# A four-block graph network on eight cores: first loads in pieces, a first projection in four products, and other unread products in the waits of the end

**Trace summary.** The page is one execution under the profiler, slowest core; times in us unless marked ns, Lnnn a source line. Parts: engine busy times, 40 slices in busy tenths (PEclk is TensorE's granted clock), DMA queues, the critical chain, the costliest instruction groups (busy, mean ns, idle before and its releaser), DMA issues.

```text
span 213.3 us, 4982 instructions; the slowest of 8 cores (210.5 to 213.3 us)
## 1 busy us (share of the span) xinstructions
PE 194.5 (91%) x1726; PEld 119.4 (56%) x1729; DVE 171.1 (80%) x401; ACT 157.2 (74%) x338; POOL 99.1 (46%) x115
## 2 busy tenths in 40 slices
PE   7789999999999999899979998999998999899571
PEld 2266567766877565465345544544555566677450
DVE  0189999999999997879889998999999987746311
ACT  2126488599968999599968887989795799866521
POOL 6000682937941859623558422325212153485721
PEclk9999999999999999999999999999999999999965
DMA  5717814000000006220222342225200200011100
GB/s 91 206 73 175 306 36 150 20 5 3 5 0 5 0 10 91 52 51 0 52 51 52 65 82 49 49 49 101 43 6 2 52 0 2 0 52 49 49 25 26
DMA packets 20807, 11.40 MB, mean 53 GB/s; under 512 B 17328, under 2 KB 17968, under 8 KB 20784
## 3 DMA queue, kind: packets, MB, share of 16 engines
q1 hardware_dynamic: 20784, 11.09, 22.0%
HBM read 5.85 MB, written 1.05 MB: 32 GB/s over the span
## 4 chain that ended last, share of the span: by engine, by line
DVE 23%; PE 13%; ACT 8%; DMA 7%; issue 5%; POOL 2%; POOLq 0%; DVEq 0%; ACTq 0%; SPq 0%
DMA hn<-h 7%; PE bank L1420 4%; PE bank L1206 4%; DVE bank L1093 3%; DVE bank L1107 3%; DVE hn L1085 2%; DVE hT L1113 2%; DVE kept L1099 2%; DVE x L1122 2%; PE bank L1412 2%; DVE stats L1026 2%; DVE agg L1078 2%; POOL h L672 2%; ACT squares L773 1%; ACT hn L836 1%
## 5 line engine op out<-in xcount | busy, mean ns | idle before, releaser
L1325 PE MATMUL bank<-h,w_hh 128*128 128x512 f16 x180 | 45.4, 379 | 1.1 <-DVE x L1122 0.8
L1325 PE MATMUL bank<-agg,w_in 128*128 128x512 f16 x180 | 45.2, 379 | 0.0
L672 POOL TENSOR_TENSOR h<-hT,h 128x512 f16<-128x512 f32 x20 | 23.2, 1159 | 43.4 <-ACT h L805 43.3
L667 POOL TENSOR_TENSOR e<-e,adj_eps 128x512 f32<-128x512 f32 x16 | 20.4, 1300 | 23.7 <-ACT adj_eps L710 22.2
L615 POOL TENSOR_TENSOR rstd<-var_eps,power 128x2 f32<-128x2 f32 (+1 forms) x23 | 19.4, 842 | 22.3 <-DVE var_eps L1031 21.5
L1325 PEld LDWEIGHTS bank<-h,w_hh 128*128 128x128 f16 x180 | 16.7, 98 | 19.5 <-DVE x L1122 1.0
L1325 PEld LDWEIGHTS bank<-agg,w_in 128*128 128x128 f16 x180 | 16.7, 98 | 17.9 <-issue 1.4
L975 DVE TENSOR_REDUCE maxima<-bank 128x4 f32<-128x512 f32 x32 | 20.4, 685 | 1.0 <-PE bank L1261 0.9
L823 ACT ACTIVATE t_r<-bank,b_half,half_unscale 128x512 f32<-128x512 f32 x20 | 15.5, 783 | 2.7 <-PE bank L1325 2.6
L836 ACT ACTIVATE hn<-bank,w_gru 128x512 f32<-128x512 f32 x20 | 13.5, 682 | 5.2 <-DVE bank L1093 5.2
L817 ACT ACTIVATE bank<-bank,b_half,half_unscale 128x512 f32<-128x512 f32 x20 | 14.8, 750 | 3.1 <-PE bank L1325 3.0
(11 more groups left out here) (130 smaller groups left out, 408.8 us busy)
## 6 DMA issues: line engine op xcount, KB each, us to landing
xT<-in_x_T SPq DMA_DIRECT2D x4, 256.0 KB, 4.2
x<-in_x SPq DMA_DIRECT2D x4, 256.0 KB, 6.3
adjT<-in_adj_T SPq DMA_DIRECT2D x4, 256.0 KB, 7.4
adj<-in_adj SPq DMA_DIRECT2D x4, 256.0 KB, 5.6
out<-x SPq DMA_DIRECT2D x3, 256.0 KB, 2.5
w_tail<-in_tail SPq DMA_DIRECT2D x1, 457.5 KB, 6.2
w_gru<-in_gru SPq DMA_DIRECT2D x1, 387.0 KB, 9.4
w_l<-in_L_weight_T SPq DMA_DIRECT2D x1, 320.0 KB, 7.3
```

The lines of the kernel that those rows point to most:

```text
L667: pool.tensor_tensor(ev, ev, adj_eps[t % PAIR][:], ALU.mult).then_inc(prob_sb[1].sem, 1)
L672: pool.tensor_tensor(h16[t % LANES][:, 1, cols], hT[t][:, cols], h16[t % LANES][:, 0, cols], ALU.subtract).then_inc(hlo_sb[t], 1)
L1325: ins = pe.matmul(dst[:, 0:CW], w(a)[:, cols], state(b), start=(start and n == 0), stop=(stop and n == 2))
```

**Timings so far.**

| | before |
|---|---|
| time, median of 3 runs | 214.29 us (213.97 to 215.98) |
| the profiled execution's own time | 215.81 us |
| span of its slowest core (core 0) | 213.3 us |
| spans of the eight cores | 210.5 to 213.3 us |
| TensorE matmuls, busy | 194.5 us, 91% |
| VectorE, busy | 171.1 us, 80% |
| ScalarE, busy | 157.2 us, 74% |
| GpSimd, busy | 99.1 us, 46% |
| DMA queue of the kernel | 11.09 MB, 22.0% of 16 engines |

**Computes.**

```python
# block 0: attention with 8 heads of 16, log(adj + 1e-6) added to the scores
scores = einsum('bhqd,bhkd->bhqk', q, k) / sqrt(16) + log(adj + 1e-6)
x = norm(x + (softmax(scores) @ v) @ Wo.T + bo)
# block 1: five steps of a gated recurrent unit
for l in range(5):
    agg = einsum('bij,bid->bjd', adj != 0, h @ weight[l])
    h = gru(agg, h)
x = norm(x + h)
# block 2: (D^-1/2 adj D^-1/2) (x @ W.T + b);  block 3: two dense layers with relu on (1 + eps) x + adj @ x
x = norm(x + dad @ (x @ W.T + b))
x = norm(x + relu(((1 + eps) * x + adj @ x) @ W1 + b1) @ W2 + b2)
```

**Change tried.** The load of `xT` of group 0 is cut into two halves of two graphs each, and the load of the first `w_qk` into its query columns and its key columns, each with a semaphore of its own. SyncE issues them behind the weights of the second four heads. The first two projections (queries, keys; 512 columns each) become four products of 256 columns: queries and keys on the first half, then queries and keys on the second half. The unread products go from (12, 2, 5, 1, 3, 1) to (8, 2, 1, 2, 2, 2, 2, 4, 2, 2): 8 at the start, none in the middle, and 19 from the last recurrent step on, where there were 10. The lists of all engines and of the banks are ordered anew throughout; the number of other pieces and what they do stay.

```diff
-WARM_UPS = (12, 2, 5, 1, 3, 1,)
+WARM_UPS = (8, 2, 1, 2, 2, 2, 2, 4, 2, 2,)
...
     "sync": """
-        load_turned:0 load_qk_weights:0.1 load_qk_weights:0 load_attention_weights:0 load_turned:1 load_tail_weights:0
-        load_group:0 load_turned:2 load_adj:0 load_gru_weights:0 load_adj:1 load_group:1 load_group:3 load_adj:2
...
+        load_qk_weights:0.1 load_second_half:0 load_first_half:0 load_first_keys:0 load_first_queries:0
+        load_attention_weights:0 load_turned:1 load_tail_weights:0 load_group:0 load_turned:2 load_gru_weights:0
+        load_adj:0 load_group:1 load_adj:1 load_group:2 load_group:3 load_adj:2 load_turned:3 turn_state:0.1
...
     "tensor": """
-        warm_up:0 project:0.0 project:0.1 project:0.2 query_rows:0.0 project:0.3 project_values:0 turn_maxima:0.0
...
-        first_dense:1 turn_last:3.1 first_dense:1.1 last_sums:2 last_dense:1 turn_second:3 first_dense:2
-        second_dense:3 first_dense:2.1 second_sums:3 last_dense:2 turn_second:3.1 warm_up:0.4 second_dense:3.1
-        last_sums:3 first_dense:3 second_sums:3.1 first_dense:3.1 last_dense:3 last_sums:3.1 first_dense:3.2
-        first_dense:3.3 last_dense:3.1 warm_up:0.5
+        warm_up:0 project_first:0 project:0.2 query_rows:0.0 project:0.3 project_values:0 query_rows:0.1
...
+        hidden_n:2.4 hidden_r:2.4 warm_up:0.1 input_r:2.4 turn_second:0 turn_last:1 second_dense:0 warm_up:0.2
+        warm_up:0.3 hidden_z:2.4 input_z:2.4 input_n:2.4 second_sums:0 hidden_r:3.4 hidden_z:3.4 warm_up:0.4
...
+        last_dense:0 last_sums:1 turn_last:3 warm_up:0.5 first_dense:1 turn_last:3.1 first_dense:1.1 last_sums:2
+        last_dense:1 turn_second:3 first_dense:2 second_dense:3 first_dense:2.1 second_sums:3 warm_up:0.6 last_dense:2
+        turn_second:3.1 second_dense:3.1 last_sums:3 first_dense:3 second_sums:3.1 first_dense:3.1 last_dense:3
+        warm_up:0.7 warm_up:0.8 last_sums:3.1 first_dense:3.2 first_dense:3.3 last_dense:3.1 warm_up:0.9
...
+            def load_first_half(t, _):
+                sp.dma_start(by_graph(xT[0][:])[:, 0:G // 2], xT_dram[:, 0:G // 2, :]).then_inc(first_half_loaded, 16)
+
+            def load_second_half(t, _):
+                sp.dma_start(by_graph(xT[0][:])[:, G // 2:G], xT_dram[:, G // 2:G, :]).then_inc(xT_loaded[0].sem, 16)
+
+            def load_first_queries(t, _):
+                sp.dma_start(w_qk[0][:, 0:P], t_in["qk"][:, 0:P]).then_inc(wqk_loaded[0], 16)
+
+            def load_first_keys(t, _):
+                sp.dma_start(w_qk[0][:, P:2 * P], t_in["qk"][:, P:2 * P]).then_inc(first_keys_loaded, 16)
...
+            def project_first(t, _):
+
+                both = [take("qk", 0, 0), take("qk", 0, 1)]
+                pe.wait_ge(first_half_loaded, 16)
+                for half in range(2):
+                    cols = slice(half * W // 2, (half + 1) * W // 2)
+                    if half:
+                        pe.wait_ge(xT_loaded[0].sem, xT_loaded[0].after(0))
+                    for which, loaded in enumerate((wqk_loaded[0], first_keys_loaded)):
+                        if not half:
+                            pe.wait_ge(loaded, 16)
+                        ins = pe.matmul(both[which][:, cols], w_qk[0][:, which * P:(which + 1) * P], xT[0][:, cols], start=True,
+                                        stop=True)
+                        if half:
+                            ins.then_inc(qk_ps.sem, 1)
```

More of the change, by code:

```diff
@@ L55 @@
+        turn_state:2.4 turn_state:3.4 store:0 store:1 store:2 store:3 store:3.1
     """,
     "gpsimd": """
[L57 to L65, removed]
@@ L71 @@
-        inverse_deviation:1.3 last_norm:1 inverse_deviation:3.2 inverse_deviation:2.3 last_norm:2 last_residual:3
-        inverse_deviation:3.6 inverse_deviation:3.3 last_residual:3.1 inverse_deviation:3.7
+        make_blank:0 make_consts:0 make_one_rows:0 make_blank:0.1 first_residual:0 weigh_in_place:0.0
+        weigh_in_place:0.1 without_diagonal:0 first_residual:1 weigh_in_place:0.2 weigh_in_place:0.3 first_residual:2
+        weigh_in_place:1.0 without_diagonal:1 weigh_in_place:1.1 weigh_in_place:1.2 inverse_root_degree:0
@@ new lines @@
+        weigh_in_place:1.3 inverse_deviation:0 inverse_deviation:0.4 without_diagonal:2 weigh_in_place:2.0
+        weigh_in_place:2.1 weigh_in_place:2.2 inverse_root_degree:1 weigh_in_place:2.3 state_low:0.0
+        inverse_deviation:1 inverse_deviation:1.4 inverse_deviation:2 state_low:1.0 inverse_deviation:2.4
+        inverse_root_degree:2 weigh_in_place:3.0 weigh_in_place:3.1 state_low:2.0 state_low:0.1 weigh_in_place:3.2
+        weigh_in_place:3.3 state_low:1.1 first_residual:3 state_low:2.1 inverse_deviation:3 inverse_deviation:3.4
@@ new lines @@
+        state_low:0.2 with_own_state:0 state_low:3.0 with_own_state:1 state_low:1.2 state_low:3.1 state_low:2.2
+        scale_rows:0 without_diagonal:3 state_low:0.3 state_low:1.3 state_low:3.2 scale_rows:1 state_low:2.3
+        state_low:0.4 with_own_state:2 scale_rows:2 state_low:1.4 state_low:3.3 state_low:2.4 inverse_root_degree:3
+        with_own_state:3 scale_rows:3 inverse_deviation:0.1 state_low:3.4 inverse_deviation:1.1 inverse_deviation:0.2
+        inverse_deviation:2.1 last_residual:0 inverse_deviation:1.2 inverse_deviation:2.2 inverse_deviation:3.1
@@ L73 @@
+        inverse_deviation:0.3 last_residual:1 last_norm:0 last_residual:2 inverse_deviation:3.5 inverse_deviation:1.3
+        last_norm:1 inverse_deviation:3.2 inverse_deviation:2.3 last_norm:2 last_residual:3 inverse_deviation:3.6
+        inverse_deviation:3.3 last_residual:3.1 inverse_deviation:3.7
     """,
     "scalar": """
-        queries:0.0 queries:0.1 values:0 exps:0.0 exps:0.1 queries:1.0 keys:1.0 queries:1.1 exps:0.2 exps:0.3
-        raise_adj:0 keys:1.1 queries:2.0 heads_out:0.0 exps:0.4 exps:0.5 exps:0.6 input_weights:0 keys:2.0
@@ new lines @@
+        input_weights:0.1 exps:0.7 input_weights:0.2 input_weights:0.3 raise_adj:1 exps:1.0 exps:1.1 exps:1.2
+        input_weights:0.4 exps:1.3 values:1 heads_out:0.1 exps:1.4 exps:1.5 exps:1.6 raise_adj:2 exps:1.7 attended:0
+        attended:0.1 keys:2.1 queries:2.1 queries:3.0 high_weights:0 keys:3.0 norm0:0 queries:3.1 first_rows_high:0
+        norm0:0.1 heads_out:1.0 values:2 exps:2.0 exps:2.1 exps:2.2 heads_out:1.1 exps:2.3 exps:2.4 exps:2.5 exps:2.6
+        first_rows_high:0.1 first_state:0 first_state:0.1 exps:2.7 attended:1 keys:3.1 state_high:0 raise_adj:3
@@ new lines @@
+        attended:1.1 heads_out:2.0 heads_out:2.1 values:3 sums_high:0 norm0:1 attended:2 first_rows_high:1
+        attended:2.1 norm0:1.1 hidden_half:0 first_state:1 first_state:1.1 first_rows_high:1.1 reset_gate:0
+        state_high:1 norm0:2 update_gate:0 first_rows_high:2 sums_high:1 exps:3.0 exps:3.1 exps:3.2 norm0:2.1 exps:3.3
+        candidate:0 hidden_half:1 first_state:2 first_state:2.1 first_rows_high:2.1 state_high:2 reset_gate:1
+        state_high:0.1 heads_out:3.0 update_gate:1 candidate:1 exps:3.4 exps:3.5 sums_high:2 exps:3.6 exps:3.7
@@ new lines @@
+        hidden_half:2 reset_gate:2 state_high:1.1 update_gate:2 sums_high:0.1 candidate:2 heads_out:3.1
+        hidden_half:0.1 reset_gate:0.1 update_gate:0.1 attended:3 state_high:2.1 attended:3.1 sums_high:1.1
+        candidate:0.1 hidden_half:1.1 reset_gate:1.1 norm0:3 first_rows_high:3 state_high:0.2 norm0:3.1 sums_high:2.1
+        first_state:3 first_state:3.1 first_rows_high:3.1 update_gate:1.1 state_high:3 candidate:1.1 hidden_half:2.1
+        sums_high:3 reset_gate:2.1 state_high:1.2 update_gate:2.1 hidden_half:3 reset_gate:3 sums_high:0.2
@@ new lines @@
+        candidate:2.1 update_gate:3 candidate:3 hidden_half:0.2 reset_gate:0.2 state_high:3.1 sums_high:1.2
+        state_high:2.2 hidden_half:1.2 update_gate:0.2 candidate:0.2 reset_gate:1.2 update_gate:1.2 state_high:0.3
+        sums_high:3.1 candidate:1.2 hidden_half:3.1 sums_high:2.2 reset_gate:3.1 state_high:1.3 update_gate:3.1
+        hidden_half:2.2 candidate:3.1 reset_gate:2.2 state_high:3.2 sums_high:0.3 update_gate:2.2 candidate:2.2
+        sums_high:1.3 hidden_half:0.3 reset_gate:0.3 state_high:2.3 update_gate:0.3 hidden_half:1.3 candidate:0.3
@@ new lines @@
+        reset_gate:1.3 sums_high:3.2 state_high:0.4 update_gate:1.3 candidate:1.3 hidden_half:3.2 sums_high:2.3
+        reset_gate:3.2 update_gate:3.2 state_high:1.4 candidate:3.2 hidden_half:2.3 reset_gate:2.3 sums_high:0.4
+        state_high:3.3 update_gate:2.3 candidate:2.3 hidden_half:0.4 reset_gate:0.4 sums_high:1.4 update_gate:0.4
+        state_high:2.4 candidate:0.4 hidden_half:1.4 sums_high:3.3 reset_gate:1.4 update_gate:1.4 hidden_half:3.3
+        reset_gate:3.3 candidate:1.4 update_gate:3.3 sums_high:2.4 norm1:0 norm1:0.1 candidate:3.3 second_turned:0
@@ L105 @@
+        hidden_half:2.4 state_high:3.4 reset_gate:2.4 update_gate:2.4 candidate:2.4 norm1:1 norm1:1.1 sums_high:3.4
+        squared:0.2 second_turned:1 hidden_half:3.4 reset_gate:3.4 update_gate:3.4 norm2:0 norm2:0.1 norm1:2 norm1:2.1
```

(95 more changed lines are left out.)

138 lines of the change are left out of this document (14 added, 124 removed).

**Effect.** Run time went down by 1.0%.

The changed kernel took 213.0 us (median of 20 runs, 210.88 to 215.59), the kernel before 214.62 us (median of 20 runs beside it, 213.56 to 217.22). The ratio is 0.990, 95% interval 0.9874 to 0.9927: about 1% faster, 2 us. Medians are over all executions; the ratios and their intervals leave out those that lie over 1.5% above the fastest of the same kernel or in which half of the chip ran at a lower clock.

What follows compares the result with a forecast made beforehand. The prediction took TensorE, nearly always busy between the two ends, to keep an earlier start: 214.3 - 1.2 (start) - 1.2 (end) = 211.9 us, with 0.2 us taken back for the reordered middle: 212.1 us, range 210.5 to 214.2 us.

Steps and rivals of the forecast that it cites:

- The start: Start of TensorE: eight unread products in place of twelve let the first product start at 5.3 us, about 1.2 us earlier.
- The middle: Between both ends of the span: TensorE is nearly always busy, and the reordered lists cost 0.2 us.
- The end: Last half of the last group: six unread products fill the 1.04 us gap and hold the clock, counted as 1.2 us.
- a way to a slower kernel: Start, end and middle: eight products too few, end ones only delay, more waits, 215.0 us; slower by over 1% 0.09.

**Why the total came out right and its parts did not.**

The forecast was 212.1 us in a range of 210.5 to 214.2 us, and the kernel took 213.0 us. Three terms made it up. The term for the end held in its mechanism; those for the start and for the middle missed by some 3 and by 3.8 us, in opposite directions, so that the total came out near by luck.

The start, forecast 1.2 us earlier: wrong. The forecast held that the twelve unread products, which ended at 6.5 us, were all that kept the first projection back, that eight would end at 4.9 us, and that five loads in place of three would let it start at 5.3 us. On the core whose timeline the forecast had read the last of these loads landed at 5.2 us, in time. On another core of the same execution of the kernel before, the first weights landed 6.0 us after their issue and the first projection started only at 7.76 us, so loads could be late there already. In the changed kernel three things went otherwise. First, the unread products start later, at 2.18 us and not at 1.53 us, because VectorE's new list makes another tile ahead of the one they read; eight end at 5.8 us. Second, and this is the larger part, the loads that the first product needs are issued third to fifth. On some cores they land late (going by the spans, in nearly every execution): in the profiled one the first half of the rows landed 7.1 us after its issue on core 5 and 2.7 us on core 1. The first projection then started at 9.3 us. Third, it ran at half the pace. Over the eight cores the first scores came 1.7 us later in the mean, and 5.1 us later on the slowest. With the loads whole and the rest as changed the kernel took 210.57 us, 2.4 us less than the changed kernel. With the five loads kept and only put in the order of use it took 210.52 us, so what costs is the order of issue.

The middle, forecast 0.2 us slower: wrong, and this is the main cause of the measured outcome. The new order of the lists makes the kernel faster. With whole loads, twelve products at the start and without the six products in the last gap it took 211.73 us against 215.37 us for the kernel before, 3.6 us less; from the first scores to the last recurrent product it needed 158.7 us in place of 162.5. The forecast took the middle as filled because TensorE was busy for 29.96 of 30 us from 30 to 60 us. From 60 to 120 us it was busy for only 57.21 of 60 us on core 1, with 1.2 us of waiting for a turned state and 1.0 us for the copy that is turned; in the new order it is busy for 59.96 of 60.

The end, forecast 1.2 us faster (1.6 us on a core whose clock falls): the mechanism held, the size was somewhat too large. Six unread products fill the gap of 1.04 us ahead of the last sums, and the last dense takes 1.13 us in place of 2.05 us. The forecast put the cost of the lower clock in the first dense at 0.87 us; by the ratio that it named it would be 0.78 us, and measured it is 0.63 us (1.73 against 1.10 us). The forecast 0.2 us that the six would hold up the chain did not come: from the last dense ahead of the sums to the first dense behind them it is 3.50 us on core 0, where it was 3.48. The stretch from the last recurrent product to the last dense is 33.3 us on all eight cores, where five of them had 34.0 to 35.4 (core 0: 34.5, so 1.2 us for the 1.6 forecast) and three 33.0 or 33.1; in the mean that is 0.7 us. Taken out of the changed kernel alone, the six products brought back 34.4 to 35.4 us on six cores, but the time of that kernel, 213.19 us, can't be told from 213.0 us, as the spread of the start lies over it. So what the end gives in the kernel's time is not shown by itself.

The sum as measured: 3.6 us from the order, 1.2 us from the fewer products at the start and the six at the end, less 2.4 us for the pieces, is 2.4 us; the medians of before and after lie 1.6 us apart and the ratio of 0.990 says 2.1 us. Each of these is good to some 0.5 us at best, as the kernel before had 214.4 to 215.4 us from one series to the next.

As a way to a slower kernel the forecast named that eight products would be too few to raise the clock before the projections. A slow first projection did come, on the cores where a load came late: in the changed kernel eight records took 3.75 us on three cores behind 1.96 to 3.55 us of idle time and 2.48 us on a fourth behind 2.80 us, and 1.97 to 2.09 us on the other four behind less than 1 us. The Trainium skill, page TensorE: Matmul & The Clock Gate, section "What's actually happening", says of the clock that "the default state is throttled, and activity releases the throttle"; the trace agrees, 3.75 us against 1.97 us for the same work. But the length of the wait is not all of it. In the changed kernel without the six products, two cores had both waited 1.7 us, and one took 3.75 us and the other 1.96. With whole loads behind eight products, one core took 3.88 us for its first six products without any wait, and another 5.00 us behind 0.89 us, where others took 2.81; behind twelve products the same six took 3.14 us at most. So the number of products may well have a part in it; no run here changes it alone.

The loads in pieces put alone into the kernel before took 216.2 us against 215.37 us, so there they gained nothing. Twelve products end there at 6.3 us on the slowest core and hide a part of the lateness that eight, ending at 5.8 us, lay open.

The Trainium skill, page DMA: Bandwidth & Descriptors, section "Rules for kernel authors", advises to coalesce many small transfers into one large one. The case agrees for the loads as the change issued them (213.0 us against 210.57 us with whole loads), but not beyond that: the same pieces in the order of use took 210.52 us, so here the order costs and not the size.

What stays open is why loads land late on some cores, most of all those issued third and later, and how far the loads issued behind them have a part in it: see the last section.

**What to carry to other kernels.**

Issue the loads that the first product needs before all others; a load moved behind two others can cost microseconds on one of eight cores, and the slowest of eight is what counts. Look at the spans of all cores and at how far they lie apart before reading the slowest one: a kernel whose fastest cores end at 207 us and whose time is 213 loses 6 us in what differs between cores. And when a diff reorders all lists, sum the idle time of the busiest engine stretch by stretch over the whole span first, as a mean of 91% hides 3 us of waiting in one stretch.

**What the runs showed of the hardware.**

On a core with late loads the DMA engines stand nearly still for half a microsecond while three issued loads are outstanding. Windows of core 5 of the changed kernel (DMA share is the last but one column):

```profile
3.50:4.00 0.50, 0.50 (x3) 1.00 0.27 73
4.00:4.50 0.50, 0.50 (x3) 1.00 0.05 13
4.50:5.00 0.50, 0.50 (x2) 1.00 0.29 68
...
6.00:7.00 1.00, 0.00 (x0) 1.00 0.81 189
7.00:8.00 1.00, 0.00 (x0) 1.00 1.14 307
8.00:9.00 1.00, 0.00 (x0) 1.00 0.81 217
```

and of core 1 in the same execution:

```profile
3.50:4.00 0.50, 0.50 (x3) 1.00 0.53 158
4.00:4.50 0.50, 0.50 (x3) 1.00 0.80 220
```

On core 5 the loads issued at 1.7, 2.2 and 2.6 us landed within 0.4 us of each other, at 8.8 to 9.2 us. What held them no run here shows. From 6 to 9 us the engines were busy again, with loads issued from 3.8 us on among them, so that these may have delayed the three further. Where nothing was issued behind the pieces, the share of core 3 was 0.03 from 4.0 to 4.5 us and 0.11 from 6 to 7 us, and its last piece landed at 7.1 us. The same standstill is there with whole loads: in the kernel before, core 4 had a share of 0.04 from 5.0 to 5.5 us, and its weights landed at 7.7 us.

The profile's granted clock does not show the slow start. It reads 1.00 in every window of core 5 up to 17 us, while the eight records of 256 columns take twice the time of those on core 1. On core 0 of the same execution, where the first projection started at 8.6 us behind 2.80 us of idle time, it does show it:

```profile
6.50:9.90 3.40, 1.33 (x6) 1.00 0.71 104
9.90:13.30 3.40, 3.40 (x17) 0.50 0.96 313
13.30:20.00 6.70, 6.32 (x107) 1.00 0.24 30
```

The clock fell to 0.50, which is 1.2 GHz, for 3.4 us, at the very start of the attention. At the start of a kernel the duration of a known product is the surer reading.
